# A convolution and windowed-attention block: softmax division moved behind the value product, new orders on every engine

**Trace summary.** How to read it: one execution, slowest core, us unless ns; L and a number is a source line. 1 busy time by engine, 2 the same in 40 slices (tenths; PEclk the granted TensorE clock), 3 DMA queues, 4 the chain that set the end, 5 groups by cost and what they waited for, 6 DMA issues and landing times.

```text
span 507.1 us, 15863 instructions; the slowest of 8 cores (505.3 to 507.1 us)
## 1 busy us (share of the span) xinstructions
PE 480.4 (95%) x6888; PEld 356.6 (70%) x6888; DVE 463.1 (91%) x715; ACT 457.0 (90%) x750; POOL 312.3 (62%) x208
## 2 busy tenths in 40 slices
PE   7767899999999999999999999999999999999886
PEld 6555677777777777777777777777777777777653
DVE  7899999999999999999999999999999999986621
ACT  3335999999999999999999999999999999999974
POOL 4136677767766676667766676667666676665530
PEclk9695999999999999999999999999999999999999
DMA  4300010111110010111110110111110110000000
GB/s 102 107 24 23 2 44 23 39 40 40 39 40 24 32 44 22 40 40 38 40 38 22 36 44 22 38 40 40 39 40 19 38 43 2 19 19 17 17 17 33
DMA packets 10500, 17.54 MB, mean 35 GB/s; under 512 B 1803, under 2 KB 6078, under 8 KB 10430
## 3 DMA queue, kind: packets, MB, share of 16 engines
q1 hardware_dynamic: 10430, 16.52, 11.0%
HBM read 10.01 MB, written 6.43 MB: 32 GB/s over the span
## 4 chain that ended last, share of the span: by engine, by line
PE 58%; DVE 18%; ACT 14%; POOL 4%; issue 4%; DMA 0%; POOLq 0%; DVEq 0%; ACTq 0%
PE ps_all L927 5%; DVE acc L662 5%; ACT L540 5%; PE ps_all L975 5%; PE ps_all L981 4%; PE ps_all L893 4%; ACT prob_t L491 3%; PE ps_all L906 3%; PE ps_all L902 3%; PE ps_all L1029 3%; PE ps_all L985 3%; PE ps_all L989 3%; PE ps_all L1040 3%; ACT prob_t L485 3%; PE ps_all L1033 3%
## 5 line engine op out<-in xcount | busy, mean ns | idle before, releaser
L662 DVE SCALAR_TENSOR_TENSOR acc<-x_in,columns_sb,acc 128x392 f32<-128x392 f32 (+1 forms) x192 | 134.7, 702 | 1.5
L362 POOL TENSOR_TENSOR prob<-soft,inv_den 128x784 f32<-128x784 f32 x32 | 56.7, 1771 | 75.6 <-DVE inv_den L748 75.6
L346 POOL TENSOR_TENSOR y_r<-y,y_r 128x392 fp32r<-128x392 f32 x32 | 33.4, 1045 | 74.7 <-ACT y_r L448 74.7
L893 PEld LDWEIGHTS ps_all<-late_sb,prob 113*128 113x128 f32 x512 | 53.5, 144 | 19.8 <-issue 6.6
L893 PE MATMUL ps_all<-late_sb,prob 113*128 113x113 f32 x512 | 63.4, 268 | 3.1 <-POOL prob L367 1.8
L367 POOL TENSOR_TENSOR prob<-soft,inv_den 128x784 f32<-128x784 f32 x32 | 55.4, 1730 | 13.8 <-DVE inv_den L758 13.8
L350 POOL TENSOR_TENSOR soft<-soft,neg_max 128x784 f32<-128x784 f32 x32 | 57.9, 1809 | 4.3 <-DVE neg_max L732 4.1
L727 DVE TENSOR_TENSOR soft<-ps_all,table 128x1568 f32<-128x1568 f32 x32 | 57.3, 1790 | 1.9 <-PE ps_all L883 1.8
L355 POOL TENSOR_TENSOR soft<-soft,neg_max 128x784 f32<-128x784 f32 x32 | 57.8, 1807 | 0.0
L372 POOL TENSOR_TENSOR z_r<-z,z_r 128x392 fp32r<-128x392 f32 x32 | 42.3, 1322 | 10.6 <-ACT z_r L513 10.6
L543 ACT ACT_TABLE_LOAD x32 | 41.1, 1283 | 0.6
(11 more groups left out here) (147 smaller groups left out, 1329.6 us busy)
## 6 DMA issues: line engine op xcount, KB each, us to landing
x_in<-in_x SPq DMA_DIRECT2D x28, 261.0 KB, 2.8
out_y<-y_out SPq DMA_DIRECT2D x32, 196.0 KB, 1.9
x_in<-in_x SPq DMA_DIRECT2D x4, 319.0 KB, 2.9
late_sb<-in_late SPq DMA_DIRECT2D x1, 640.0 KB, 5.8
qkv_centre_sb<-in_qkv_centre SPq DMA_DIRECT2D x1, 256.0 KB, 4.7
wmask<-in_win_mask SPq DMA_DIRECT2D x1, 196.0 KB, 5.9
bias_q<-rel_rows SPq DMA_DIRECT2D x7, 10.7 KB
bias_q<-bias_q SPq DMA_DIRECT2D x1, 75.0 KB
```

Of the source, the lines that this page charges most:

```text
L362: pool.tensor_tensor(prob[:, n % 2, 0 * ROWS_H:1 * ROWS_H, 0:N], half_of_soft(n, 0), per_row(inv_den, 0), ALU.mult).then_inc(prob_ready[0], 1)
L662: return dve.scalar_tensor_tensor(out=sums, in0=src(dy, dx), scalar=scale, in1=sums, op0=ALU.mult, op1=ALU.add)
L893: ins = pe.transpose(to[:, p * 128:p * 128 + QUERIES], prob[0:QUERIES, n % 2, m:m + 2, :].rearrange("q e k -> q (e k)"), ident[0:QUERIES, ...
```

**Old kernel.**

- median of 3 runs: 508.75 us (508.57 to 508.76)
- profiled execution, own time: 508.88 us
- its span, slowest core: 507.1 us (cores 505.3 to 507.1)
- TensorE busy: 480.4 us (95%)
- TensorE weight loads: 356.6 us (70%)
- VectorE busy: 463.1 us (91%)
- ScalarE busy: 457.0 us (90%)
- GpSimd busy: 312.3 us (62%)
- 16 DMA engines: 11.0% of their time for q1; 16.52 MB

**Task.**

```python
x = conv_general_dilated(x, k_hwio, padding='SAME', feature_group_count=ch) + x   # centre tap is 0
shortcut = x
y = roll(_ln(x, norm1_w, norm1_b), (-3, -3))
q, k, v = windows(y) @ qkv_w.T                       # per window and head
attn = softmax(q @ k.T * scale + bias + mask, axis=-1)
out = attn @ v
x = shortcut + roll(out @ proj_w.T + proj_b, (3, 3))
z = gelu(_ln(x, norm2_w, norm2_b) @ fc1_w.T + fc1_b) @ fc2_w.T + fc2_b
return x + z
```

**Modification.**

- GpSimd no longer multiplies the exponentials by the inverted row sums. ScalarE writes the exponentials straight into `prob`, which is transposed and multiplied with v undivided.
- VectorE inverts all 32 row sums of a strip at once, turns them with a 32x32-block transpose, and the DMA queue writes them to DRAM and reads them back spread over the channels' partitions. VectorE multiplies the product with v by them as it leaves PSUM (`attention`), in place of ScalarE's copy.
- The centring matrix is multiplied into the qkv and fc1 weights once, in the prologue; the fp32 centring of the strips stays as it was. The large late weights are loaded earlier.
- More buffers, another assignment of PSUM banks, and new orders and lags in the steps of every engine. The hand-written first steps of VectorE are gone.

```diff
-IN, X0S, VS, SOFTS, X1S, GELUS = 3, 4, 4, 2, 2, 1
+IN = 5
+X0S = 7
+VS = 4
+SOFTS = 2
+X1S = 4
+GELUS = 2
+ACCS = 3
+SQS = 2
+RSTDS = 2
+YS = 2
+QS = 2
+PROBS = 2
+INVS = 2
+ATTNS = 2
+ZS = 2
+OUTS = 2
+ROWS_D = 2
+PTS = 1
+XRS = 2
+LATE = 6
 TAPS = [(dy, dx) for dy in range(3) for dx in range(3) if (dy, dx) != (1, 1)]
-BANK = {"centre_1": 4, "variance_1": 1, "product_q": 2, "product_k": 0, "product_v": 5, "transposes_0": 6,
-        "transposes_1": 4, "prob_by_v": 0, "projection": 6, "centre_2": 3, "variance_2": 7, "fc1_0": 6,
-        "fc1_1": 4, "fc1_2": 7, "fc1_3": 7, "fc2": 5}
+BANK = {"centre_1": (7,), "variance_1": (0,), "product_v": (0,), "product_q": (2,),
+        "product_k": (5,), "scores": (1,), "transposes_0": (1,), "transposes_1": (2,),
+        "prob_by_v": (3,), "projection": (4,), "centre_2": (4,), "variance_2": (1,),
...
+        inv_den = sb("inv_den", [C, INVS, GROUPS * PAIRS * 2])
+        inv_across = sb("inv_across", [C, INVS, 32])
+        inv_wide = sb("inv_wide", [C, INVS, PAIRS, C])
...
+            def put_d(n):
+                sp.wait_ge(inv_turned, n + 1)
+                sp.dma_start(bass.AP(tensor=rows_d.tensor, offset=n % ROWS_D * 32 * C, ap=[[32, 4], [C, 32], [1, 32]]), inv_across[:, n % INVS, :]).then_inc(inv_stored[n % ROWS_D], 16)
+
+            def get_d(n):
+                landed(sp, inv_stored, n)
+                sp.dma_start(inv_wide[:, n % INVS], bass.AP(tensor=rows_d.tensor, offset=n % ROWS_D * 32 * C,
+                                                            ap=[[PAIRS * C, HEADS], [0, HD], [1, PAIRS * C]])).then_inc(inv_in[n % INVS], 16)
...
             def step(t):
-                on(store, t - 74)
-                on(load, t - 66)
+                on(store, t - 16)
+                on(load, t - 6)
+                on(put_d, t - 11)
+                on(get_d, t - 11)
...
-            def probabilities_0(n):
-                if n == 0:
-                    low_weights()
-                pool.wait_ge(den_ready[0], n + 1)
-                pool.tensor_tensor(prob[:, n % 2, 0 * ROWS_H:1 * ROWS_H, 0:N], half_of_soft(n, 0),
-                                   per_row(inv_den, 0), ALU.mult).then_inc(prob_ready[0], 1)
-
-            def probabilities_1(n):
-                pool.wait_ge(den_ready[1], n + 1)
-                pool.tensor_tensor(prob[:, n % 2, 1 * ROWS_H:2 * ROWS_H, 0:N], half_of_soft(n, 1),
-                                   per_row(inv_den, 1), ALU.mult).then_inc(prob_ready[1], 1)
...
             def step(t):
-                on(low_1, t - 1)
-                on(shift_0, t - 2)
-                on(shift_1, t - 2)
-                on(probabilities_0, t - 2)
-                on(probabilities_1, t - 2)
-                on(low_2, t - 3)
+                on(shift_0, t - 9)
+                on(shift_1, t - 9)
+                on(low_1, t - 7)
+                on(low_2, t - 11)
 
...
-            def attention(n):
-                act.wait_ge(pv_mm, n + 1)
-                act.activation(windows(attn[:]), by_window(ps("prob_by_v")), ACT.Copy).then_inc(attn_ready, 1)
...
             def step(t):
+                on(root_2, t - 8)
+                on(copy_k_odd, t - 5)
+                on(exponentials_1, t - 6)
+                on(copy_prob_t_0, t - 6)
+                on(copy_v_even, t - 5)
+                on(gelu_set, t - 9)
+                on(gelu_2, t - 9)
+                on(gelu_0, t - 9)
+                on(high_1, t - 4)
+                on(high_2, t - 8)
+                on(gelu_1, t - 9)
+                on(square_1, t - 3)
+                on(gelu_3, t - 9)
+                on(log_exp_set, t - 7)
                 on(log_1, t - 3)
-                on(copy_k_odd, t - 4)
+                on(copy_prob_t_1, t - 6)
                 on(root_1, t - 3)
-                on(high_2, t - 6)
-                on(copy_prob_t_0, t - 5)
-                on(gelu_set, t - 6)
-                on(copy_prob_t_1, t - 5)
-                on(gelu_2, t - 6)
-                on(high_1, t - 3)
-                on(gelu_0, t - 6)
-                on(gelu_1, t - 6)
-                on(gelu_3, t - 6)
-                on(attention, t - 5)
-                on(log_exp_set, t - 5)
-                on(copy_v_even, t - 3)
-                on(exponentials_0, t - 4)
-                on(copy_q, t - 3)
-                on(square_2, t - 5)
-                on(exponentials_1, t - 4)
-                on(copy_k_even, t - 3)
-                if t != 3:
-                    on(square_1, t - 2)
-                on(log_2, t - 5)
-                on(root_2, t - 5)
+                on(square_2, t - 7)
+                on(copy_k_even, t - 4)
+                on(exponentials_0, t - 5)
+                on(log_2, t - 7)
+                on(copy_q, t - 4)
 
...
+            def inverses(n):
                 dve.wait_ge(den_sum[1], n + 1)
-                dve.reciprocal(inv_den[:, 1 * ROWS_H:2 * ROWS_H], den[:, 1 * ROWS_H:2 * ROWS_H])\
-                   .then_inc(den_ready[1], 1)
+                dve.reciprocal(inv_den[:, n % INVS, :].rearrange("q (g e p) -> q g e p", g=GROUPS, e=2),
+                               den[:].rearrange("q (g p e) -> q g e p", g=GROUPS, e=2)).then_inc(den_ready, 1)
+
+            def inv_t(n):
+                dve.wait_ge(den_ready, n + 1)
+                dve.transpose(inv_across[:, n % INVS, :], inv_den[:, n % INVS, :]).then_inc(inv_turned, 1)
+
+            def attention(n):
+                landed(dve, inv_in, n)
+                dve.wait_ge(pv_mm, n + 1)
+                dve.tensor_tensor(windows(attn[:, n % ATTNS, :]), by_window(ps("prob_by_v", n)),
+                                  inv_wide[:, n % INVS].rearrange("c p (e q) -> c (p e) q", e=2)[:, :, 0:N]
...
             def step(t):
+                on(tap_3, t - 1)
+                on(residual_2, t - 9)
+                on(maxima_0, t - 4)
+                on(tap_4, t - 1)
+                on(residual_1, t - 6)
+                on(maxima_1, t - 4)
+                on(tap_5, t - 1)
+                on(tap_0, t)
+                on(tap_6, t - 1)
+                on(normalise_1, t - 2)
+                on(sums_0, t - 4)
+                on(copy_v_odd, t - 3)
                 on(normalise_2, t - 6)
-                on(inverses_1, t - 5)
-                on(tap_5, t - 2)
-                on(residual_2, t - 7)
-                on(normalise_1, t - 3)
-                on(tap_6, t - 2)
-                on(add_table, t - 4)
-                on(tap_7, t - 2)
-                on(maxima_0, t - 4)
-                on(tap_0, t - 1)
-                on(maxima_1, t - 4)
-                on(tap_1, t - 1)
-                on(residual_1, t - 5)
-                on(copy_v_odd, t - 3)
-                on(sums_0, t - 4)
-                on(tap_2, t - 1)
-                on(tap_3, t - 1)
-                on(inverses_0, t - 4)
-                on(tap_4, t - 1)
+                on(attention, t - 5)
+                on(tap_7, t - 1)
+                on(tap_1, t)
                 on(sums_1, t - 4)
+                on(tap_2, t)
+                on(inverses, t - 4)
+                on(inv_t, t - 4)
+                on(add_table, t - 3)
 
             offset_features()
...
             ins.then_inc(bias_mm, 1)
+            pe.wait_ge(scaled, 1)
+            pe.matmul(ps_s[:, 3, 0:3 * C], centre, wqkv, start=True, stop=True).then_inc(folded, 1)
             pe.wait_ge(hidden_ready, 1)
             for r, (r0, r1) in enumerate(((0, C), (C, REL * REL))):
...
+            pe.wait_ge(scaled, 2)
+            pe.matmul(ps_all[:, LATE, :], centre, wfc1_ln, start=True, stop=True).then_inc(folded, 1)
+            pe.wait_ge(b_v_ready, 1)
...
             def step(t):
-                on(transposes_3, t - 3)
-                on(fc1_2, t - 4)
-                on(fc1_0, t - 4)
-                on(fc1_1, t - 4)
-                on(fc1_3, t - 4)
-                on(prob_by_v, t - 3)
-                on(product_v, t - 1)
-                on(projection, t - 3)
-                on(product_q, t - 1)
-                on(product_k, t - 1)
-                on(centre_2, t - 3)
-                if t != 1:
-                    on(centre_1, t)
-                on(fc2_0, t - 4)
-                on(variance_2, t - 3)
-                on(fc2_1, t - 4)
-                on(variance_1, t)
-                on(fc2_2, t - 4)
-                on(fc2_3, t - 4)
-                on(transposes_0, t - 2)
-                on(transposes_1, t - 2)
-                on(scores, t - 1)
-                on(transposes_2, t - 2)
+                on(fc2_2, t - 10)
+                on(variance_2, t - 8)
+                on(product_v, t - 5)
+                on(prob_by_v, t - 7)
+                on(transposes_0, t - 6)
+                on(transposes_1, t - 6)
+                on(fc1_2, t - 9)
+                on(fc1_0, t - 9)
+                on(scores, t - 5)
+                on(fc2_1, t - 10)
+                on(fc2_3, t - 10)
+                on(fc1_1, t - 9)
+                on(fc1_3, t - 9)
```

(168 more changed lines are left out.)

344 lines of the change are left out of this document (154 added, 190 removed), and 2 rows, old and new, of the table BANK.

**Forecast.** The prediction took TensorE to set the pace, at 14.15 us of a 14.3 us strip. It summed 508.75 + 1 (steady) + 6 (ends) + 1 (prologue) to about 517 us, shaded to 515 us, 80% range 501 to 530 us.

**Outcome.** Change in run time: +6.3%.

The changed kernel takes 540.66 us (540.65 to 540.81) against 508.75 us: 31.9 us more, a ratio of 1.063 (95% interval 1.061 to 1.065).

The account below looks back on a forecast made before the run.

Parts of the forecast that it names:

- the steady part: Steady stretch of strips: 14.1 us a strip, still just under TensorE; between -3 and +6 us, +1 us likeliest.
- the ends: Pipeline fill: TensorE lacks fc1 and fc2 products for 2.5 steps more, about 7 us a strip; priced at +6 us.
- the prologue: Before the strips: the longer weight folding costs +1 us.
- VectorE, put at 13.7 us of a 14.3 us strip: Steady strips: VectorE takes 13.7 us, TensorE 14.15; with the added work VectorE reaches 14.1 us, still just under TensorE.
- The added work of VectorE: Each strip: a multiplication of about 0.57 us and a small transpose, for one reciprocal of 0.24 us less: about +0.4 us.
- The copy taken from ScalarE and the multiplications from GpSimd: Each strip: ScalarE loses a 533 ns copy, GpSimd 3.5 us of multiplications with 4.8 us spare; the latter worth nothing directly.
- the way to 498 us: Rival: VectorE's taps lose collisions, TensorE its weight-load gaps, 0.4 us a strip; fill hides: 498 us; overall chance of faster 0.31.
- The trip through DRAM hides: Each strip: the trip through DRAM has over half a step to land, so it hides.

**Why the prediction was wrong.**

The forecast was 515 us (501 to 530), with 1 us for the steady part, 6 us for the ends and 1 us for the prologue. The changed kernel took 540.66 us against 508.75 us. The first two terms were too small, and the first was wrong in kind.

**The main cause.** VectorE was full before the change, and the change made its part of a strip longer, by new work and by more waiting behind GpSimd. VectorE now sets the pace, at 15.02 us a strip instead of 14.31, which is 19.0 of the 31.9 us; the rest lies at the ends of the deeper pipeline (below). The longest of these waits is that of tap_0, the first of a strip's eight convolution taps. In the new order of VectorE it stands where GpSimd's second subtraction of the maxima is under way. A tap reads two operands from SBUF, and it does not get through while such a GpSimd instruction runs: it ends 0.42 us after the GpSimd instruction has. tap_0 took 1.86 us instead of 0.61, in 28 of the 32 strips, on the engine that was full. With that GpSimd instruction cut from 784 to 49 elements (and the exponential behind it scaled, every other instruction kept) the kernel took 514.25 us, 26.4 of the 31.9 us less, tap_0 641 ns, and a strip 14.09 us instead of 15.02. The 26.4 us are what tap_0's whole wait is worth, and part of that wait was there before the change (see the added work below). With one operation that reads PSUM put ahead of tap_0, tap_0 fell by just that operation's 0.47 us and its end stayed bound to GpSimd's.

The page "SBUF — State Buffer" of the Trainium skill, section "Who interferes with whom", says it as a rule: a VectorE instruction with two SBUF inputs contends with a GpSimd instruction that reads SBUF, the one issued second waits for the whole of the other, and one with at most one SBUF input (outside the modes that use both ports) does not contend. The traces agree on VectorE's side: 1.86 us against 0.61 for a tap, 0.55 to 0.61 us as always for operations with one operand in PSUM. They agree on GpSimd's side too: its subtraction of the maxima took 1.81 us or more in the 29 strips in which a tap was under way when it began, and 1.50 us in the last three strips, where the taps had run out. So its usual 1.82 us hold 0.32 us of waiting. And taps under GpSimd's 3.52 us memset of `v`, which reads nothing, took 0.63 us each.

**VectorE, put at 13.7 us of a 14.3 us strip, was to take the added work and stay just under TensorE.** This is the step that failed. It was read from the stretch 80 to 480 us, where VectorE is busy 384.69 of 400 us. The last 20 us of it lie behind the taps, and VectorE is busy 12.40 us in them. From 200 to 400 us VectorE was busy 197.72 of 200 us and TensorE 198.38: both full, VectorE with 14.15 us of a 14.31 us strip. Whatever VectorE gained in length had to show, and VectorE, busy 199.14 of 200 us afterwards, took the place of TensorE (190.22) as the bound.

**The added work of VectorE, put at 0.4 us a strip.** Counted from each instruction's start to the next one's, over 24 strips from the sixth tap_0 on, it was 0.67 us: 0.47 for the multiplication, 0.20 for the reciprocal and the transpose. The forecast took off one reciprocal of 0.24 us, but the one that is left is twice as large and takes 0.38 us counted this way, more than the two together before (0.32 us). The forecast let VectorE's waits behind GpSimd only shrink; instead the eight taps took 0.43 us more in sum, 5.73 to 6.15 us: tap_0 0.80 us more, the others 0.37 less. The rest of the step took 0.31 us less; together that is 0.79 us a strip in these 24 strips. The kernel before had such collisions (a tap waiting behind GpSimd) too, 0.57 us on tap_0 and 0.37 on tap_1 in the strip looked at, so the new order raised them by some 0.4 us a strip and did not invent them. So more of what the change added to a strip is new work than new waiting. The two don't simply add: with tap_0's collision gone the added work hid, as forecast, behind TensorE's pace; with it in place, giving the multiplication back to ScalarE, without the division, was worth 8.4 us. What only the added 0.43 us of waiting cost was not measured.

**The copy taken from ScalarE and the multiplications from GpSimd, put at nothing directly.** Right: both engines are further from full than before (ScalarE 182.09 of 200 us, GpSimd 73.74), and the time rose. That their relief would clear VectorE's taps of collisions was named as the way to 498 us. GpSimd's busy time did fall from 312.3 to 193.6 us, but one instruction of what remained stood under tap_0. Cutting that one short did bring the strip to 14.09 us, below the old 14.31.

**The trip through DRAM hides.** Right: VectorE has no idle time (0.0 us) before the multiplication.

**The ends, put at 6 us for the deeper pipeline.** The forecast looked for the cost in the fill, where TensorE lacks the fc1 and fc2 products of 2.5 steps more. The time was lost where those products are made up, behind the taps, and it was twice as much: 12.7 us net, 16.2 us more there and 3.5 us less up to the fifth tap_0. Behind the last tap_0 TensorE had 83.54 us of work in 87.9 us, against 63.59 in 71.7 before (the first row is before, the second after):

```profile
435.40:507.10 71.70, 63.59 (x837) 44.28 (x836) 40.00 (x59) 59.65 (x94) 33.63 (x24) 1.00 0.05 19
```

```profile
450.90:538.80 87.90, 83.54 (x1080) 59.92 (x1078) 55.14 (x82) 76.24 (x119) 24.30 (x19) 1.00 0.12 38
```

That is 19.95 us of stored-up products, for the 2.6 steps more between a strip's first product and its last 7.7 us a step, about the 7 us a strip of the forecast; what was wrong was to let the taps' time pay for most of it. With the kernel before made to run fc1, gelu, fc2 and the last residual two strips later, with the buffers and waits that this needs, the time rose by 12.4 us, to 521.15 us, 8.9 us of it behind the last tap_0 and none of it given back at the start.

**The prologue, put at +1 us for the weight folding.** The fifth tap_0 starts 3.5 us earlier than before on the slowest core, and earlier on all others; what the folding costs does not show there.

The kernel without tap_0's collision shows what is left of the loss: 11.7 us more at the ends and 6.0 us less in the steady strips give 5.7 us, measured 5.5. What stays open is how much a better place for tap_0 would give: of two orders tried on the changed kernel, the one with the first normalisation ahead of tap_0 brought 3.8 us, for tap_3 now waited longer behind another GpSimd instruction, and the one that moved the second residual there as well cost 62.5 us, because that residual came too late for TensorE's fc2.

**What to carry to other kernels.**

Look for the full engines in a stretch that has no end of the pipeline in it, and count every engine at about 99% there as the bound: here two were. On VectorE mark the instructions with two operands in SBUF and see in the timeline what GpSimd does under each; put those with an operand in PSUM, or with one operand, under GpSimd's work, and judge a new order by the length of the same instruction before and after. Depth costs the engine that has work stored up when the source dries up: here 4.5 us behind the last tap for each strip of depth, about 6 us in all.

**What the runs showed of the hardware beyond what was expected.**

- A tap blocked by GpSimd finished 0.41 to 0.43 us after GpSimd's end in every case shown, for starts 0.55 to 1.44 us ahead of that end: the GpSimd instruction's end sets the tap's end, so the tap waits and does not just run slower. Its length in the profile contains the wait, so VectorE's busy share, 199.14 of 200 us, contains idle lanes.
- GpSimd waits for a tap as well. In the changed kernel its subtraction of the maxima takes 1.82 us behind a tap (first two rows), and 1.50 us in one of the last strips, where no tap is left (last two):

```profile
315.97 0.61 DVE L703 SCALAR_TENSOR_TENSOR acc<-x_in,columns_sb,acc 128x392 f32<-128x392 f32 x1
316.13 1.82 POOL L424 TENSOR_TENSOR soft<-soft,neg_max 128x784 f32<-128x784 f32 x1
...
490.64 1.50 POOL L420 TENSOR_TENSOR soft<-soft,neg_max 128x784 f32<-128x784 f32 x1
492.10 1.50 POOL L424 TENSOR_TENSOR soft<-soft,neg_max 128x784 f32<-128x784 f32 x1
```

  The run with the copy on ScalarE and both operations moved shows it in the steady part: from the seventh strip on no tap ran into the start of the first subtraction, and it took 1.49 to 1.51 us, while the second, with a tap under way at its start up to the 29th strip, took 1.81 us or more until then.
- Not every GpSimd instruction holds a tap up. Five taps ran under the memset of `v` in 3.28 us:

```profile
8.19 3.52 POOL L393 MEMSET v<- 128x4096 f32 x1 [6.80 <-DVE soft L661]
...
8.71 3.28 DVE L703 SCALAR_TENSOR_TENSOR acc<-x_in,columns_sb,acc 128x392 f32<-128x392 f32 x5
```

- With the collision gone TensorE ran at 14.09 us a strip with 199.31 of 200 us busy; in the kernel before it was busy 198.38 of 200 us at 14.31 us a strip. A busy share of 99% was not yet its own pace.
- A place won in VectorE's order moves the instructions behind it against GpSimd's: tap_3 went from 0.85 to 1.20 us when tap_0 was relieved of 0.47 us.
